# A router's exponential on ScalarE, its ranks in two halves of four experts, and a new order around them

**Profile.** One profiled execution on the slowest core, in us unless ns is written; L12 is line 12 of the kernel. 1 busy time (PEld: TensorE's weight loads), 2 busy tenths in 40 slices (PEclk: granted clock), 3 DMA queues, 4 the chain that ended last, 5 costly groups with the idle time before them and its releaser, 6 DMA issues.

```text
span 259.9 us, 4409 instructions
## 1 busy us (share of the span) xinstructions
PE 233.7 (90%) x1771; PEld 158.3 (61%) x1771; DVE 159.4 (61%) x271; ACT 139.4 (54%) x255; POOL 43.0 (17%) x40
## 2 busy tenths in 40 slices
PE   0999789999999999998999999996764799999994
PEld 0865456656665666576566645883644587777752
DVE  3184987678767777655679531547486776666501
ACT  1264787668566776763567648635514181445200
POOL 2008149502600068000000000004003000000000
PEclk9999999999999999999999999999995799999999
DMA  7999102000000000900008020900076009994001
GB/s 201 363 418 414 45 0 81 3 3 0 3 0 0 3 0 0 321 4 0 0 8 318 3 71 15 327 0 0 0 251 235 3 3 322 334 338 142 3 0 40
DMA packets 14124, 27.74 MB, mean 107 GB/s; under 512 B 525, under 2 KB 10453, under 8 KB 13781
## 3 DMA queue, kind: packets, MB, share of 16 engines
q1 hardware_dynamic: 14104, 27.47, 30.1%
HBM read 27.21 MB, written 0.26 MB: 106 GB/s over the span
## 4 chain that ended last, share of the span: by engine, by line
PE 78%; DVE 11%; ACT 4%; issue 2%; POOL 1%; DMA 1%; POOLq 1%; DVEq 0%; ACTq 0%
PE ps L460 15%; PE ps L429 14%; PE ps L372 13%; PE ps L582 11%; PE ps L564 4%; PE ps L525 3%; PE ps L589 3%; PE ps L490 3%; PE ps L510 2%; PE ps L396 2%; PE ps L479 2%; DVE region_q L839 1%; PE ps L450 1%; DVE region_a L839 1%; DVE nmax L965 1%
## 5 line engine op out<-in xcount | busy, mean ns | idle before, releaser
L965 DVE TENSOR_REDUCE nmax<-ps 128x1 f32<-128x1024 f32 x32 | 39.1, 1222 | 24.7 <-PE ps L429 24.7
L689 ACT ACTIVATE region_t<-ps 128x512 f16<-128x512 f32 x64 | 34.9, 595 | 35.2 <-PE ps L372 35.0
L429 PE MATMUL ps<-region_x,region_q 128*128 128x512 f16 x192 | 46.7, 379 | 0.5 <-DVE region_q L839 0.5
L460 PE MATMUL ps<-region_t,region_c 128*128 128x512 f16 x192 | 46.2, 379 | 0.0
L839 DVE SCALAR_TENSOR_TENSOR region_t<-ps,region_t 128x512 f16<-128x512 f32 x64 | 41.0, 682 | 1.9 <-ACT region_t L689 1.8
L738 ACT ACTIVATE region_p<-ps,nmax 128x1024 f32<-128x1024 f32 x32 | 35.7, 1116 | 4.1 <-DVE nmax L965 4.1
L372 PE MATMUL ps<-ident,region_p 128*128 128x128 f32 x256 | 33.8, 274 | 1.5 <-DVE region_q L839 0.8
L372 PEld LDWEIGHTS ps<-ident,region_p 128*128 128x128 f32 x256 | 29.4, 140 | 9.0 <-DVE region_q L839 1.2
L429 PEld LDWEIGHTS ps<-region_x,region_q 128*128 128x128 f16 x192 | 18.5, 98 | 20.8 <-issue 1.5
L460 PEld LDWEIGHTS ps<-region_t,region_c 128*128 128x128 f16 x192 | 18.8, 98 | 16.1
L317 POOL TENSOR_TENSOR region_c<-ctx_in,region_c 128x1024 f16<-128x1024 f32 x4 | 8.5, 2131 | 61.6 <-ACT region_c L694 61.6
(11 more groups left out here) (142 smaller groups left out, 324.9 us busy)
## 6 DMA issues: line engine op xcount, KB each, us to landing
region<-in_L_ffn_w_dram SPq DMA_DIRECT2D x8, 1024.0 KB, 6.6
region_c<-in_L_ffn_w_dram SPq DMA_DIRECT2D x4, 1024.0 KB, 7.3
region_q<-in_L_ffn_w_dram SPq DMA_DIRECT2D x4, 1024.0 KB, 7.2
ctx_in<-in_ctx_dram SPq DMA_DIRECT2D x4, 512.0 KB, 6.4
region<-in_L_attn_k_dram SPq DMA_DIRECT2D x1, 2048.0 KB, 15.3
region<-in_L_attn_v_dram SPq DMA_DIRECT2D x1, 2048.0 KB, 17.7
region_a<-in_L_xattn_Wq_dram SPq DMA_DIRECT2D x2, 512.0 KB, 5.8
wo_sb<-in_L_xattn_Wo_dram SPq DMA_DIRECT2D x1, 1024.0 KB, 10.9
```

Of the source, the lines that this page charges most:

```text
L429: mm = pe.matmul(score_ps(g)[:, half * BANK:(half + 1) * BANK], qt[:, qw, b, 2 * t:2 * t + 2, :], ctxT[:, cw, b % 2, half * BANK:(half + 1 ...
L460: mm = pe.matmul(bank(1, PV), ctx_sb[:, cw, b, c], pT[:, pw, k % 2, c, :], start=(c == 0 and cw + pw == 0), stop=(c == KC - 1 and cw == 1))
L689: act.mul(dst, bank(1, u % 2), scale).then_inc(turn_act, 1)
L965: dve.tensor_reduce(nmax[:, g:g + 1], score_ps(g), AX.X, ALU.max, negate=True).then_inc(maxed, 1)
```

**Starting point.**

- median of 3 runs: 263.0 us (262.07 to 263.09)
- the profiled execution: 261.82 us, its span 259.9 us
- granted TensorE clock, mean of the span: 0.98
- busy PE / DVE / ACT / POOL: 90% / 61% / 54% / 17%
- chain that ended last: PE 78%, DVE 11%, ACT 4%, issue 2%

**Computes.**

```python
x = x + cross_attention(layernorm(x), ctx)            # 16 heads, 1024 keys
s = layernorm(x) @ k.T                                # bank of 2048 keys
x = x + gelu(s / norm(s) * sqrt(2048)) @ v            # exact (erf) gelu
# mixture of 8 experts on t = layernorm(x)
p = softmax(t @ router_w.T)                           # 4 x 64 x 8
gate, idx = top_k(swapaxes(p, 1, 2), 17)              # each expert takes 17 of a batch's 64 tokens
y = gelu(t[idx] @ w1 + b1) @ w2 + b2
x = x + zeros.at[idx].add(y * gate)
```

**Modification.** The softmax's exponential moves from GpSimd (a power of e) to ScalarE's Exp, which reads the logits in PSUM with scale and bias and gives the sum too; the argument and the sum disappear from VectorE, and the probability is no longer needed for the spread. Spread, matmul, compare and reduction work on two halves of four experts. ScalarE's order has loads of the Exp and Gelu tables by unread activations; half 1's gelus and evictions alternate; half 0's token cast comes behind them; the last gather eviction comes ahead of the third expert's weight scaling. VectorE splits the first expert's weights in two places, and half 0's ranks come ahead of half 1's four splits of the transposed bank activations.

```diff
-            def router_exp(j):                     # GpSimd
-                pool.wait_ge(larg_ok, j + 1)
-                pool.tensor_tensor(lexp[:, j, :], euler[:, 0:1].to_broadcast([P, E]), larg[:, j, :],
-                                   ALU.pow).then_inc(lexp_ok, 1)
...
             def spread_prob(j):                    # TensorE
-                pe.wait_ge(spread_ok, j + 1)
-                pe.matmul(bank(j, 2), same_batch[:, :], spread_in.rearrange("p e t -> p (e t)"),
-                          start=True, stop=True).then_inc(spread_ps, 1)
+                for h in range(2):
+                    pe.wait_ge(spread_ok, 2 * j + h + 1)
+                    pe.matmul(bank(j, 2 + h, EH * SEQ), same_batch[:, :],
+                              spread_in[:, h * EH:(h + 1) * EH].rearrange("p e t -> p (e t)"),
+                              start=True, stop=True).then_inc(spread_ps, 1)
...
+            def router_exp(j):                     # ScalarE
+                act.wait_ge(lmax_ok, j + 1)
+                act.activation(lexp[:, j, :], bank(j, 1)[:, D:D + E], ACT.Exp, bias=lbias[:, j:j + 1],
+                               scale=rstd[:, j:j + 1], accum_out=lsum[:, j:j + 1]).then_inc(lexp_ok, 1)
...
-            bank_norm(1)
+            load_table(ACT.Exp)
+            bank_norm(1, (0, 1))
+            router_exp(0)
+            bank_norm(1, (2, 3))
+            load_table(ACT.Gelu)
+            bank_gelu(1, 0)
+            bank_gelu(1, 1)
+            bank_turned(1, (0,))
+            bank_gelu(1, 2)
+            bank_turned(1, (1,))
+            bank_gelu(1, 3)
+            bank_turned(1, (2, 3))
+            load_table(ACT.Exp)
             tokens_hi(0)
-            bank_gelu(1)
-            bank_turned(1, range(4))
             gathered(0)
             x2_turned(1)
+            router_exp(1)
             tokens_hi(1)
+            load_table(ACT.Gelu)
+            gathered(1)
             first_hi(2)
-            gathered(1)
...
             def router_max(j, n):                  # VectorE
...
-                dve.tensor_scalar(larg[:, j, :], logits, rstd[:, j:j + 1], lbias[:, j:j + 1], ALU.mult,
-                                  ALU.add).then_inc(larg_ok, 1)
-            def router_prob(j):
-                dve.wait_ge(lexp_ok, j + 1)
-                link(dve.tensor_reduce(lsum[:, j:j + 1], lexp[:, j, :], AX.X, ALU.add))
-                link(dve.reciprocal(lrec[:, j:j + 1], lsum[:, j:j + 1]))
-                link(dve.tensor_scalar(prob[:, j, :], lexp[:, j, :], lrec[:, j:j + 1], None, ALU.mult))
-                dve.scalar_tensor_tensor(out=spread_in, in0=per_expert(prob[:, j, :]), scalar=PROB_FLOOR,
-                                         in1=per_token(own_column[:, :]), op0=ALU.max, op1=ALU.mult).then_inc(spread_ok, 1)
-                dve.scalar_tensor_tensor(out=own_bound, in0=per_expert(prob[:, j, :]), scalar=PROB_FLOOR,
-                                         in1=per_token(tie_factor[:, :]), op0=ALU.max, op1=ALU.mult).then_inc(dve_step, 1)
+            def router_spread(j):
+                nonlocal steps
+                dve.wait_ge(lexp_ok, j + 1)
+                link(dve.reciprocal(lrec[:, j:j + 1], lsum[:, j:j + 1]))
+                for h in range(2):
+                    es = slice(h * EH, (h + 1) * EH)
+                    dve.scalar_tensor_tensor(out=spread_in[:, es], in0=per_expert(lexp[:, j, es]), scalar=lrec[:, j:j + 1],
+                                             in1=per_token(own_column[:, :]), op0=ALU.mult, op1=ALU.mult).then_inc(spread_ok, 1)
+                for h in range(2):
+                    es = slice(h * EH, (h + 1) * EH)
+                    dve.scalar_tensor_tensor(out=own_bound[:, es], in0=per_expert(lexp[:, j, es]), scalar=lrec[:, j:j + 1],
+                                             in1=per_token(tie_factor[:, :]), op0=ALU.mult, op1=ALU.mult).then_inc(dve_step, 1)
+                dve.tensor_scalar(prob[:, j, :], lexp[:, j, :], lrec[:, j:j + 1], None, ALU.mult).then_inc(dve_step, 1)
+                steps += 3
             def ranks(j):
...
+                for h in range(2):
+                    es = slice(h * EH, (h + 1) * EH)
+                    dve.wait_ge(spread_ps, 2 * j + h + 1)
+                    dve.tensor_tensor(above[:, es], bank(j, 2 + h, EH * SEQ).rearrange("p (e t) -> p e t", e=EH),
+                                      own_bound[:, es], ALU.is_gt).then_inc(dve_step, 1)
+                for h in range(2):
+                    es = slice(h * EH, (h + 1) * EH)
+                    dve.wait_ge(dve_step, steps + h + 1)
+                    last = dve.tensor_reduce(rank[:, j, es], above[:, es], AX.X, ALU.add)
...
             bank_turned(0, (2, 3))
+            first_lo(0, (0,))
             residual1(1)
...
             ln = variance(x2, [0])
+            first_lo(0, (1,))
             x2_turned(0)
-            first_lo(0)
             router_max(0, ln)
             normalise(x2, [0], ln)
+            router_spread(0)
             mean_square(1)
-            router_prob(0)
+            ranks(0)
             bank_turned(1, range(4))
             tokens_lo(0)
-            ranks(0)
             first_lo(1)
             residual2(1)
...
-            router_prob(1)
+            router_spread(1)
             tokens_lo(1)
             ranks(1)
             gathered(1)
```

More of the change, by code:

```diff
@@ L1 @@
 from contextlib import ExitStack
-from math import e as EULER
+import itertools
 import concourse.bass as bass
@@ L15 @@
 WSCALE = 256.0
-PROB_FLOOR = 1e-30
 BELOW_ONE = 1.0 - 2.0 ** -24
@@ L75, in perceiver_kernel @@
         tie_factor = sb("tie_factor", [P, SEQ])
-        euler = sb("euler", [P, 1])
         slot_no = sb("slot_no", [P, NJ, AS])
@@ L83, in perceiver_kernel @@
         mhalf = sb("mhalf", [P, 1])
-        unread = sb("unread", [P, 1])
+        unread = sb("unread", [P, 5])
         nmax = sb("nmax", [P, TILES])
@@ L97, in perceiver_kernel @@
         prob = sb("prob", [P, NJ, E])
-        larg = sb("larg", [P, NJ, E])
         rank = sb("rank", [P, NJ, E])
@@ L206, in perceiver_kernel @@
         logit_ps = sem("logit_ps")
-        larg_ok = sem("larg_ok")
+        lmax_ok = sem("lmax_ok")
         lexp_ok = sem("lexp_ok")
@@ L244, in odd @@
             return even(kind, n) + 1
+        EH = E // 2
         MISC_ORDER = [("r", 0), ("r", 1), ("r", 2), ("r", 3), ("r", 4), ("v", 0), ("v", 1), ("r", 5), ("r", 6), ("r", 7)]
@@ L322, in _ @@
                 pool.tensor_tensor(x1[:, j], x_sb[:, j], bo_bc[:, :], ALU.add).then_inc(resid, 1)
-            link(pool.memset(euler[:, :], EULER))
             link(pool.memset(same_batch[:, :], 0.0))
@@ L358, in _ @@
                     power()
-                    if n in (5, 7):
-                        router_exp(j)
                 else:
@@ L757, in _, with bank_norm @@
                     x1_turned(0)
-            def bank_norm(j):
-                for n in range(4):
+            def bank_norm(j, ns):
+                for n in ns:
                     act.wait_ge(bank_ps, 4 * j + n + 1)
@@ L762, in bank_norm, with bank_gelu @@
                                    accum_out=ssq[:, j, n:n + 1]).then_inc(squared, 1)
[L763 to L766, removed]
+            def bank_gelu(j, n):
+                    act.wait_ge(squared, 4 * (j + 1))
+                    act.wait_ge(rstd_ok, (3, 6)[j])
                     act.activation(act_bank[:, j, n * BANK:(n + 1) * BANK], bank(j, n), ACT.Gelu,
                                    scale=rnorm[:, j:j + 1]).then_inc(gelued, 1)
+            loads = itertools.count()
             def load_table(function):
-                act.activation(unread[:, :], mhalf[:, :], function)
+                at_ = next(loads)
+                act.activation(unread[:, at_:at_ + 1], mhalf[:, :], function)
             def bank_turned(j, us):
@@ L795, in first_hi @@
                     act.mul(w1_split[e % 3][:, 0, c], w1_sb[e % RING][:, c], WSCALE).then_inc(w1_hi, 1)
-            bank_norm(0)
+            bank_norm(0, range(4))
             load_table(ACT.Gelu)
             recip_copy(GROUPS - 1)
-            bank_gelu(0)
+            for n in range(4):
+                bank_gelu(0, n)
             bank_turned(0, (0, 1))
@@ L891, in x1_lo, with first_lo @@
                         bank(1, MISC, D).rearrange("p (c t) -> p c t", c=DC)).then_inc(x1T_ok, 1)
-            def first_lo(e):
-                for c in range(DC):
+            def first_lo(e, cs=range(DC)):
+                for c in cs:
                     dve.wait_ge(w1_hi, DC * e + c + 1)
@@ L929, in per_expert @@
             def per_expert(row):
-                return row.rearrange("p (e a) -> p e a", a=1).to_broadcast([P, E, SEQ])
+                return row.rearrange("p (e a) -> p e a", a=1).to_broadcast([P, EH, SEQ])
             def per_token(row):
-                return row.rearrange("p (a t) -> p a t", a=1).to_broadcast([P, E, SEQ])
+                return row.rearrange("p (a t) -> p a t", a=1).to_broadcast([P, EH, SEQ])
```

(31 more changed lines are left out.)

**Forecast.** It took the bound to be TensorE's wait for the VectorE, GpSimd and ScalarE chain between bank stage and experts; 0.7 + 2.0 + 0.7 - 0.4 = 3.0 us gained, so 260.0 us, range 258.3 to 261.9.

**After the run.** The edit saved 1.2% of the run time.

The changed kernel took 259.62 us (median of 4, 259.07 to 261.14) beside 262.96 us for the kernel before: the ratio is 0.9877, with a 95% interval of 0.9829 to 0.9924, so 2.0 to 4.5 us fewer. The profiled execution took 259.84 us with a span of 257.9 us, 2.0 us less than the span before.

The account below looks back on a forecast made before the run.

Parts of the forecast that it names:

- The first half gains 0.7 us at half 1's residual: First half's bank stage: ranks leave the chain (about 1.8 us), table loads take some back; net gain 0.7 us at the residual.
- The ranks left the chain: VectorE, first half: ranks ahead of weight split and residual cost about 1.8 us; moved into 1.67 us of idle time.
- The gelus started 0.8 us later: ScalarE, second half's gelus: the table load before them starts them about 0.9 us later.
- the alternation of gelus and evictions: ScalarE: first eviction no longer waits for all four gelus (2.42 us together), so the load's loss is about given back.
- The load behind the last eviction: ScalarE table load behind the last eviction: delays the token split by about 1 us.
- The exponential on ScalarE takes 2.0 us from half 1's router: Second half, power to spread matmul: 3.2 us replaced by some 1.4; with the dropped argument operation about 2.0 us go.
- 0.8 at most was allowed for: Second half's router on ScalarE: an activation with its sum takes 0.8 us at most.
- The halves save 0.7 us behind the spread matmul: Second half, matmul to end of one-hot (4.07 us): in halves, compares overlap the second matmul, saving 0.7 us.
- The weight scaling takes back 0.4 us: ScalarE: third expert's weight scaling between last gather eviction and first expert's gelu costs an estimated 0.4 us.
- The way to slower that was named: Table loads not hidden, two on gelu/token path, one at second exponential: 4 times 1.5 us, 265 us; slower 0.05.

**Why the prediction was right, and where it was not.**

The time was right: 260.0 us forecast, 259.62 us measured, and 260.26 us in ten further executions. The main cause of the gain is a shorter chain ahead of the experts, in which TensorE waits for VectorE, ScalarE and GpSimd. From half 0's residual to the end it lost 2.5 us (85.65 to 83.12). With half 0's ranks alone put back in front of half 1's residual the kernel took 262.28 us, a ratio of 0.9989 to the kernel before (0.9956 to 1.0021): without that move nothing is left of the gain, even with the faster router in place. The stretch to half 1's residual was 1.86 us longer there, and a lower clock took 0.66 us more behind it. The other large part is the stretch of half 1's router, 3.4 us shorter; with all eight experts ranked at once the kernel took 261.74 us, with the exponential back on GpSimd 260.73 us. What ScalarE's table loads and a fall of TensorE's clock cost is already taken off in the 2.5 us, and since the clock answers to every edit, the parts don't simply add up.

- *The first half gains 0.7 us at half 1's residual.* This step failed: the residual came 0.88 us later (20.49 to 21.37 us from half 0's). The parts that were forecast were right. The ranks left the chain (1.86 us when put back). The gelus started 0.8 us later (182.95 against 181.60, less the 0.53 us by which this execution was late), and the alternation of gelus and evictions gave it back: the first value matmuls started 0.1 us earlier. Only 0.5 of the 0.8 is the load. The other 0.3 was in no term: VectorE now splits half of the first expert's weights ahead of copying half 0's transposed residual (copy at 177.12 us against 175.76, 0.8 us later without the 0.53), so that the router's matmuls and the scores behind them come later on TensorE. The load behind the last eviction cost 1.1 us, VectorE's wait for the token cast; with the token cast put ahead of it, the stretch fell from 21.37 to 19.91 us, 0.25 us of it by a clock that rose sooner. What the sum left out is the granted clock. It fell to 1.2 GHz from 186 to 189 us, after TensorE had waited 2.0 us for the gelus and 0.9 us for the first split, and twelve matmuls took 2.72 us instead of 1.47. With 24 useless transposes in these waits the clock stayed at 2.4 GHz and the stretch was 19.79 us, 0.70 less than before, as forecast. So -1.9 for the ranks, +1.1 for the load and +1.6 for the clock make +0.8, close to the 0.88 measured.
- *The exponential on ScalarE takes 2.0 us from half 1's router.* Right, and a little small: from the logits' maximum to the spread it was 3.26 us before and 1.13 after, 2.13 less, and 0.2 more because half a spread is enough to start the matmul. The exponential with its sum took 0.45 us, where 0.8 at most was allowed for. As a net gain this move is worth less. With the exponential back on GpSimd and the loads gone, the router was 1.86 us longer and half 0's part 1.92 us shorter, and what remained of the difference, 1.2 us up to the end, showed in a low clock behind the one-hot. In that run the new order of VectorE also let the mean of half 1's squared scores wait 1.4 us for the power, so the 1.2 us hold for this order only, and what the move is worth by itself stays open.
- *The halves save 0.7 us behind the spread matmul.* They saved 0.41 us from the matmul's start to the one-hot's (3.63 to 3.22), so this term was too large; with the 0.2 us of earlier start, counted above, it is 0.6. With all eight experts at once the stretch from residual to one-hot was 0.67 us longer.
- *The weight scaling takes back 0.4 us.* It took back nothing: from the one-hot to the first expert's second matmuls it was 4.80 us both times. The first gelu started 0.2 us after its input was there (206.35 against 206.17), while TensorE was at other matmuls until 207.86.
- *Not forecast at all:* half 1's transposes and router matmuls ran at full clock, 0.66 us faster (from residual to logits' maximum 2.68 us before, 2.02 after). With 2.13, 0.20 and 0.41 that makes the 3.40 us of the router's stretch. So the clock took 1.6 us in one place and gave 0.7 in another.

Two errors thus largely cancelled: the first half came out 1.6 us worse, the second and what lies behind it 1.1 us better than the terms. That the total came so near is in part luck; the ranks' move and the shorter router are not. The way to slower that was named was three table loads on the path, reckoned as four times 1.5 us; added to 260.0 us that is 266, and not the 265 it names. It happened with one load only, the one ahead of the token cast: the load ahead of half 1's gelus was made good by the alternation, the first held up one square of the norm (176.83 against 175.55 us) and the next one was on time again, and the last ran while ScalarE had nothing due until 203.89.

The Trainium skill's page "ScalarE: Activation LUTs", section "What ACT_TABLE_LOAD costs", gives 1283 ns for a load and about 2.66 us with a drain. The trace agrees with the first (1.28 us each) and not with the second: the last eviction ended at 191.69, the load ran from 191.71 to 192.99, the activation that asks for it began at 193.00 and the token cast at 193.11, so 1.42 us in all. Here the measurement decides.

**What to carry to other kernels.**

When an operation moves to another engine, count what its table loads displace there in every place where they stand, and look where an in-order queue lets something else go first: one line moved, the token cast ahead of the load, was worth 1.5 us in the trace. The order around the operation belongs to the move: with the exponential on ScalarE the mean of the squares lost nothing behind the spread, with the exponential on GpSimd it came 1.4 us later there. Work that nothing waits for yet (here half 0's ranks) belongs into a wait that its engine has anyway, not ahead of a residual that starts the next chain. And in a stage of short bursts TensorE's granted clock is a term of the sum: read it in windows of a few microseconds before and after, since here twelve matmuls behind waits of 2.0 and 0.9 us took 2.72 us and not 1.47.

**What the runs showed of the hardware that was not expected.**

The granted clock fell to 1.2 GHz within a stage whose waits on TensorE were only 2.0 and 0.9 us long, with transposes between them, and came back at about 189 us; in the kernel before, a wait of 2.4 us and one of 1.1 us, with a spread matmul and the transposes between them, left it at 2.4 GHz, and it fell later, near 195 us. With the exponential on GpSimd in the new order, waits of 1.0, 1.7 and 0.9 us left it at 2.4 GHz as well, from 183 to 198 us. What decides between these cases, no run shows. Where it falls decides what it costs: over value matmuls on the chain it was 1.6 us. Useless transposes in the waits kept it up there, and it fell from 195 us on instead. The Trainium skill's page "TensorE: Matmul & The Clock Gate", section "HAM oscillation — how this bites in real kernels", tells of a clock that goes down and up again because TensorE waits for DMA; here the waits were for ScalarE and VectorE, and the granted clock went the same way.

GpSimd's power on 128 x 1 elements took 1.46 us in the changed kernel, beside a weight split of 1.22 us on VectorE that ran at the same time (175.99 to 177.21, the power from 176.15 to 177.61), and 0.55 us in its other places on as many elements. It took 1.46 us there in all seven traces of kernels with the new order, and 0.55 in the kernel before, where it ran almost wholly ahead of that split (175.62 to 176.17, the split from 176.11). It was not on the chain, and no run was made to isolate it.
